# Cross-attention with residual and layer norm on eight cores: query rows and mask rows copied by DMA inside SBUF

### Which function is being tuned?

```python
# x, ctx: (32, 256, 256) f32; 16 heads of 16; mask (32, 256, 256) hides keys, the same for every query head
qs, ks, vs = (t @ w, split into heads, for (x, wq), (ctx, wk), (ctx, wv))
scores = einsum('bhqd,bhkd->bhqk', qs, ks) / sqrt(16)
scores = where(mask, -inf, scores)
attn   = einsum('bhqk,bhkd->bhqd', softmax(scores), vs)
out    = attn @ wo + x
result = layernorm(out) * gamma + beta
```

### Which lines change?

ScalarE and GpSimd wrote the mask rows of batches 1 to 3 in four copies each (two halves, two groups of heads). Now one GpSimd operation writes one copy for all three batches, ahead of `spread_lo(0)`, and three DMAs from SBUF to SBUF write the other copies; SyncE issues them ahead of the loads of `x_in`, once GpSimd is done. The query rows of `q_max` for batches 1 to 3 were copied by VectorE (batch 1) and ScalarE (batches 2 and 3); now two DMAs for each batch bring them from `q_mask`. Batch 0 is as before.

```diff
@@ SyncE @@
             load_xT(3)
+            own, beside = HALF[1], HALF[0]
+            sp.wait_ge(s_mask_too, 1)
+            sp.dma_start(q_mask[0][own, 1:B, 1, :].bitcast(F32),
+                         q_mask[0][own, 1:B, 0, :].bitcast(F32)).then_inc(s_mask_copied, 16)
+            for g in range(NG):
+                sp.dma_start(q_mask[1][beside, 1:B, g, :].bitcast(F32),
+                             q_mask[0][own, 1:B, 0, :].bitcast(F32)).then_inc(s_mask_copied, 16)
             for b in range(B):
                 sp.dma_start(x_in[b][:, :, :], ...
...
+                def copy_q(b):
+                    sp.wait_ge(s_q_mask, b + 1)
+                    if b >= 2:
+                        sp.wait_ge(s_scores, 2 * NG * (b - 1) * blocks)
+                    for half, r in enumerate(HALF):
+                        sp.dma_start(q_max[half][r, b % 2, :, :].bitcast(F32),
+                                     q_mask[half][r, b, :, :].bitcast(F32)).then_inc(s_q_copied[b], 16)
+                for b in range(1, B):
+                    copy_q(b)
@@ GpSimd @@
-            def mask_rows(half):
-                r = HALF[1 - half]
+            def mask_rows():
+                r = HALF[1]
                 pool.wait_ge(s_mask[0], 32)
-                pool.tensor_scalar(q_mask[half][r, 1, :, :], m_in[r, 0, 1, :].unsqueeze(1).to_broadcast([BK, NG, S]),
-                                   -BIG, None, ALU.mult).then_inc(s_mask_too, 1)
-                pool.wait_ge(s_mask_too, half + 1)
+                pool.tensor_scalar(q_mask[0][r, 1:B, 0, :], m_in[r, 0, 1:B, :], -BIG, None, ALU.mult).then_inc(s_mask_too, 1)
+                pool.wait_ge(s_mask_too, 1)
...
             pool.wait_ge(s_k_first_too, 1)
+            mask_rows()
             spread_lo(0, 1)
-            mask_rows(0)
-            mask_rows(1)
             spread_hi(1, 1)
@@ ScalarE @@
-                    if u in MASK_AT:            # {1: 2, 4: 3}
-                        mask_rows(MASK_AT[u])
-                    if u in COPY_AT:            # {2: 2, 3: 3}
-                        copy_q(COPY_AT[u], 0)
...
-                    if u in COPY_AT:
-                        copy_q(COPY_AT[u], 1)
@@ VectorE @@
-                    if u == 1:
-                        for half, r in enumerate(HALF):
-                            last = dve.tensor_copy(q_max[half][r, 1, :, :], q_mask[half][r, 1, :, :].bitcast(F32))
-                        last.then_inc(s_q_max_too, 1)
@@ TensorE @@
-                if b == 1:
-                    pe.wait_ge(s_mask_too, 2)
+                if b:
+                    pe.wait_ge(s_mask_copied, 48)
...
-                        if b == 1:
-                            pe.wait_ge(s_q_max_too, 1)
+                        if b:
+                            pe.wait_ge(s_q_copied[b], 32)
```

More of the change, by code:

```diff
@@ L160, in build @@
         s_q_proj, s_q_mask, s_q_max, s_q_lo = sem("s_q_proj"), sem("s_q_mask"), sem("s_q_max"), sem("s_q_lo")
-        s_q_mask_too, s_q_max_too = sem("s_q_mask_too"), sem("s_q_max_too")
+        s_q_mask_too = sem("s_q_mask_too")
+        s_q_copied = [sem(f"s_q_copied{b}") for b in range(B)]
+        s_mask_copied = sem("s_mask_copied")
         s_q_lo_zero = [sem(f"s_q_lo_zero{h}") for h in range(2)]
@@ L195, in build @@
         Q_AT = {0: 2, 1: 3}
-        MASK_AT = {1: 2, 4: 3}
         V_AT = 2
-        COPY_AT = {2: 2, 3: 3}
         block = ctx.enter_context(nc.Block())
@@ L428, in _, with first_mask_rows @@
             last.then_inc(s_beside[0], 1)
-            def mask_rows(b):
+            def first_mask_rows():
                 act.wait_ge(s_mask[0], 32)
[L433 to L437, removed]
+                r = HALF[1]
+                act.activation(q_mask[0][r, 0, :, :], m_in[r, 0, 0, :].unsqueeze(1).to_broadcast([BK, NG, S]), ACT.Copy,
+                               scale=-BIG).then_inc(s_mask_rows, 1)
             def round_k(blocks, n, p):
@@ L477, in _ @@
             round_k(1, 0, 0)
-            mask_rows(0)
+            first_mask_rows()
             round_q(0)
@@ L810, in max_first @@
                     pe.wait_ge(s_k_hi, b)
-                if b == 1:
-                    pe.wait_ge(s_mask_too, 2)
+                if b:
+                    pe.wait_ge(s_mask_copied, 48)
                 else:
-                    pe.wait_ge(s_mask_rows, max(b, 1))
+                    pe.wait_ge(s_mask_rows, 1)
                     pe.wait_ge(s_mask_first, 1)
@@ L869, in scores @@
                         pe.wait_ge(s_max_rows, u + 1)
-                        if b == 1:
-                            pe.wait_ge(s_q_max_too, 1)
+                        if b:
+                            pe.wait_ge(s_q_copied[b], 32)
                         else:
-                            pe.wait_ge(s_q_max, 2 * max(b, 1))
+                            pe.wait_ge(s_q_max, 2)
                         pe.wait_ge(s_k_lo, b + 1)
```

### What did one profiled run look like?

The page is one execution under the profiler, slowest core; times in us unless marked ns, Lnnn a source line. Parts: engine busy times, 40 slices in busy tenths (PEclk is TensorE's granted clock), DMA queues, the critical chain, the costliest instruction groups (busy, mean ns, idle before and its releaser), DMA issues.

```text
span 63.5 us, 1233 instructions; the slowest of 8 cores (62.3 to 63.5 us)
## 1 busy us (share of the span) xinstructions
PE 52.5 (83%) x381; PEld 41.4 (65%) x381; DVE 47.5 (75%) x107; ACT 40.4 (64%) x86; POOL 36.6 (58%) x58
## 2 busy tenths in 40 slices
PE   2999995599999999999996999899999999930000
PEld 2787983487997698596793795794976966600000
DVE  3688269975932999999999499599797799988000
ACT  4990063701968999999999999996669745300000
POOL 4778564999996009980019991381671898484000
PEclk9999999999999999999999999999999999998555
DMA  0686999999720000000000000002002002222500
GB/s 0 159 133 191 312 307 313 281 312 299 148 63 10 0 0 0 0 0 0 5 0 5 10 0 0 0 5 81 1 0 88 5 1 82 82 93 88 163 23 4
DMA packets 3772, 5.19 MB, mean 82 GB/s; under 512 B 432, under 2 KB 2224, under 8 KB 3760
## 3 DMA queue, kind: packets, MB, share of 16 engines
q1 hardware_dynamic: 3760, 5.05, 27.8%
HBM read 4.00 MB, written 1.05 MB: 79 GB/s over the span
## 4 chain that ended last, share of the span: by engine, by line
PE 53%; ACT 21%; DVE 11%; issue 6%; POOL 1%; DVEq 0%; POOLq 0%; ACTq 0%
PE sc L893 11%; PE sc L757 9%; PE p_w L919 8%; ACT probs L500 5%; PE sc L819 4%; PE p_v L935 4%; ACT q_mask L456 3%; PE p_w L769 3%; PE p_q L935 3%; ACT q_max L490 3%; PE p_v L793 3%; PE p_q L793 3%; ACT guess L510 2%; DVE k_hi L609 2%; ACT q_mask L435 2%
## 5 line engine op out<-in xcount | busy, mean ns | idle before, releaser
L313 POOL TENSOR_TENSOR k_hi<-kT_hi,head_rows 64x512 fp32r<-64x512 f32 x7 | 7.5, 1071 | 9.7 <-PE sc L893 8.2
L635 DVE TENSOR_REDUCE row_max<-sc 128x16 f32<-128x1024 f32 x7 | 8.6, 1225 | 1.8 <-PE sc L819 1.7
L500 ACT ACTIVATE probs<-sc 128x512 f32<-128x512 f32 x16 | 9.1, 592 | 1.2 <-PE sc L893 0.9
L313 POOL TENSOR_TENSOR k_lo<-kT_lo,head_rows 64x512 fp32r<-64x512 f32 x8 | 8.5, 1058 | 1.5 <-DVE kT_lo L588 1.0
L490 ACT ACTIVATE q_max<-sc 64x256 fp32r<-64x256 f32 x16 | 6.1, 379 | 4.4 <-PE sc L860 4.2
L757 PE MATMUL sc<-neg_max 128*128 128x256 f32 x16 | 6.5, 580 | 1.3 <-DVE neg_max L567 1.3
L819 PEld LDWEIGHTS sc<-k_hi,q_mask 128*128 128x128 f32 x32 | 4.3, 188 | 4.2 <-issue 2.7
L819 PE MATMUL sc<-k_hi,q_mask 128*128 128x256 f32 x32 | 5.8, 305 | 1.2 <-DVE q_mask L621 1.0
L359 POOL TENSOR_TENSOR rstd<-var_eps,neg_half 128x1 f32<-128x1 f32 x6 | 3.3, 551 | 6.0 <-DVE var_eps L685 5.8
L893 PE MATMUL sc<-q_mask,k_hi 128*128 128x256 f32 x32 | 6.7, 292 | 0.0
L893 PE MATMUL sc<-q_max,k_lo 128*128 128x256 f32 x32 | 6.4, 283 | 0.0
(11 more groups left out here) (88 smaller groups left out, 119.6 us busy)
## 6 DMA issues: line engine op xcount, KB each, us to landing
xT<-x_t SPq DMA_DIRECT2D x4, 256.0 KB, 6.3
x_in<-x SPq DMA_DIRECT2D x4, 256.0 KB, 7.6
out<-y SPq DMA_DIRECT2D x8, 128.0 KB, 2.5
cT<-ctx_t SPq DMA_DIRECT2D x2, 128.0 KB, 4.3
wk_sb<-wk SPq DMA_DIRECT2D x1, 256.0 KB, 4.2
wq_sb<-wq SPq DMA_DIRECT2D x1, 256.0 KB, 5.6
wv_sb<-wv SPq DMA_DIRECT2D x1, 256.0 KB, 6.5
wo_sb<-wo SPq DMA_DIRECT2D x1, 256.0 KB, 7.0
```

Source lines behind the costliest of these rows:

```text
L313: return pool.tensor_tensor(to, kT[r, :, b % PB, :].bitcast(F32).unsqueeze(2).to_broadcast([r.stop - r.start, NG, HH, BK]), head_rows[r, : ...
L500: last = act.activation(probs[u % 2][:, half * 2:half * 2 + 2, :], sc[u % 2][:, half, :].rearrange("p (c s) -> p c s", c=2), ACT.Exp, scal ...
L635: dve.tensor_reduce(row_max[u % 2][:, kb, :], sc[u % 2][:, :, :].rearrange("p h (r c) -> p (h r) c", c=BK), AX.X, ALU.max).then_inc(s_max_ ...
```

### How fast was the old version?

| | |
|---|---|
| time, median of 3 runs | 65.14 us (65.04 to 65.46) |
| profiled execution | 65.45 us, span 63.5 us on the slowest core |
| TensorE busy, share of the span | 52.5 us, 83% |
| VectorE / ScalarE / GpSimd busy | 47.5 / 40.4 / 36.6 us |
| chain that ended last | PE 53%, ACT 21%, DVE 11%, issue 6% |
| `q_max` from `q_mask` on ScalarE (L465) | 6 of 628 ns |
| mask rows on ScalarE (L435) | 5 of 629 ns |
| mean granted TensorE clock, slowest core | 0.959 |

### Faster or slower?

Run time went up by 2.4%.

The changed kernel took 66.66 us (median of 4, 66.16 to 67.08), the kernel before 65.26 us beside it (65.04 to 65.46). The ratio is 1.0244, 95% interval 1.0187 to 1.0301: slower by 1.4 us, or 2.4%. For three kernels further down (runs 2 to 4) only a median is given, since too few of their executions were free of a disturbance that shows as one die slower than the other, and the traces of runs 1 and 2 come from executions that had it.

A forecast was written before the change was run, and what follows sets the result against it. TensorE, which hardly rests from the first turned maxima to the last unit, was taken to set the time. 65.14 us plus 1.9 for the late mask fill minus 0.8 of returned waits gave 66.2 us, range 64.3 to 67.0.

The forecast's parts named there:

- the sum: Whole kernel: 65.14 us before, plus 1.9 us lost at the start, minus 0.8 us of returned TensorE waits, 66.2 us.
- late mask fill: Batch 0 start: VectorE's fill, held until GpSimd's mask operation ends, would end near 12.6 instead of 10.65, 1.9 us late.
- near 10.0: Batch 0 start: when k_hi was taken to be through and GpSimd's mask operation to begin, ending near 12.2 us.
- 2.2 us by estimate: GpSimd's mask operation for three batches: 768 elements, scaled from a 512-element fill of 1.49 us.
- its own waits, about 0.8 us: TensorE, about 12.6 to 50 us: waits of 0.63 us for exponentials and some 0.2 us before batch four's maxima return.
- With no slack behind them nearly everything moves: After the first maxima: nearly everything moves as late as the mask fill, 1.9 us.
- The transfers should be in time: Mask copies issued near 12 to 13 us, needed past 21; batch 1 q_max ready about 20.3, needed near 27.
- The fill runs beside GpSimd without being held; then the time is 64.3 us: Strongest rival, at the u8 mask fill: only returned waits remain, 64.3 us; faster by over 1% was given 0.2.

The follow-up runs named there:

- runs 2 to 4: The changed kernel with spread_lo(0) back ahead of the mask rows, 70.59 us; with spread_hi(1) behind the first neg_max, 68.29 us; with both, 71.45 us.
- runs 1 and 2: The kernel before with one GpSimd mask operation moved ahead of spread_lo(0), 65.43 us; the changed kernel with spread_lo(0) back ahead of the mask rows, 70.59 us.

### Why was the prediction right, and where its reasons were not?

The forecast was 66.2 us (64.3 to 67.0), slower by 1.1 us over 65.14; measured were 66.66 us, 1.4 us over 65.26, ratio 1.0244 (1.0187 to 1.0301). Direction and size held, the size in part by luck: the 1.9 us that the sum put on a late mask fill did not occur, and 1.2 us came there by other ways. The main cause is the new order of GpSimd's early work: its mask operation now runs ahead of the spreading of batch 0's low keys, beside VectorE's mask fill, and the spreading of batch 1's high keys (`spread_hi(1)`) now comes soon enough to run beside a short VectorE operation that TensorE waits for. This order stretches the time from TensorE's first maxima to the first turned maxima from 3.90 to 5.09 us (mean of 8 cores), +1.19 us, out of a span that grew by 1.20 us in the mean. Shown by a pair on one chip, both with batch 1's query copy left on VectorE: in the changed GpSimd order the kernel took 66.17 us (ratio 1.0106, 1.0065 to 1.0146), and with that order put back and the next spreading held until `neg_max` was written 65.03 us (0.9895, 0.9853 to 0.9936), the stretch being 4.88 and 3.82 us. Each half of the cure alone, with all copies by DMA, gave only part: with the mask operation put back behind the low keys the stretch was 4.42 us, with the next spreading held back 4.67 us, with both 3.82.

Point by point:

- *"VectorE's 64x512 mask fill falls inside GpSimd's mask operation and ends 1.9 us late, and the first maxima move by as much."* This step failed. The first maxima began at 11.24 us instead of 11.23 in the mean. One reading in it was off by itself: GpSimd's `k_hi` was through at 9.44 us (8.40 and 1.04), and near 10.0 was the end of VectorE's; from 9.44 the same reasoning gives 1.4 us. On seven of the eight cores the mask operation began at 8.78 to 9.25 us. Where GpSimd had begun first, the fill took 0.70 to 0.90 us instead of 0.41 and ended about 1 us before GpSimd's operation did; on two cores, where both waited for the mask transfer, it began first and took 0.42. The mask operation itself was sized well: 2.2 us by estimate, 2.13 to 2.46 measured.
- The neighbouring damage wasn't foreseen. The 0.3 us longer wait was on four cores followed by a granted clock of 0.50 for about 3 us (5.51 us for the stretch instead of 3.82). Over the kernels traced with this mask operation, the clock fell in this stretch on 8 of 24 cores with it ahead of the spreading of the low keys, and on none of 32 with it behind. On the other four cores of the changed kernel the negated maxima that TensorE turns, `neg_max`, 0.17 to 0.20 us on seven cores before, took 0.32 to 1.03 us, as it ran beside `spread_hi(1)`, which GpSimd now reached before it (4.49 to 4.77 us). Holding back `spread_hi(1)` alone made `neg_max` 0.17 us again on all cores and left the clock falling on three. With both cured all cores were back at 3.82. A third part is hidden in this: VectorE's read of the word that picks the branch, just ahead of `neg_max`, took 0.64 to 1.14 us instead of 0.54 to 0.55, so that `neg_max` started 0.24 us later in the mean (0.60 us on one core). The read took 0.64 us or more on all 24 cores, of three kernels, on which the first mask copy had been issued 1.3 us or more before it, and on none of the other 48; that the copies slow it is likely, but no kernel moved the copies alone.
- *"TensorE can only give back its own waits, about 0.8 us."* Right: from the first to the last turned maxima 31.87 became 31.01 us, 0.86 less, although ScalarE shed 4.7 us of work.
- *"With no slack behind them nearly everything moves."* Right, but the sum lacked two terms. From the last turned maxima to the last output projection took 8.12 us instead of 7.80 in every kernel that shed the copies, whatever its early stretch; the timeline shows VectorE's `attn` there at 0.97 instead of 0.62 us beside GpSimd's affine steps, which is a reading and was not tested. The end grew by 0.55 us; of this 0.34 is SyncE's last jump, over the code of the branch that isn't taken: 0.52 us to the next instruction instead of 0.17 on all 8 cores. It was 0.17 again in the three kernels in which that skipped code had two or six DMA issues fewer.
- *"The transfers should be in time."* Right only by a margin that the slowdown itself supplied. The batch 1 copies were issued near 21 us behind 1.3 MB of loads and the longest took up to 6.8 us to land; one profiled core waited 0.49 us. With the early stretch put right and nothing else, this wait was 2.2 to 4.1 us on every core and the kernel took 71.45 us against 65.31. With the loads then issued behind these copies it vanished, 65.58 us against 65.58.
- *"The fill runs beside GpSimd without being held; then the time is 64.3 us."* The condition was mostly true, the price not: the loss had other ways to happen. The returned waits, less 0.32 us in the last unit, were seen once GpSimd's order was cured and the late copy taken away: ratio 0.9895, a gain of 0.7 us.

The two kernels that differ only in who copies batch 1 have ratios of 1.0244 and 1.0106, each against its own runs of the kernel before (65.26 and 65.58 us). 0.34 us of the difference is the last branch; how much of the rest is the late copy in executions that weren't traced stays open.

The page "SBUF — State Buffer" of the Trainium skill, section "Who interferes with whom", says that of VectorE in its two-port modes and GpSimd the first to issue has the shared pair for the whole instruction and the other is blocked. `neg_max` agrees: it ended at 16.75 us with GpSimd's operation at 16.73. The mask fill doesn't: it ended at 10.36 us inside a GpSimd operation that ran from 8.94 to 11.40, and there the measurement decides.

### What carries over to other kernels?

When work leaves a crowded engine, look first at what its waits were worth to the one that sets the pace (here 0.86 us), and then at every small operation on that one's path which the moved work will now run beside. A 0.17 us operation held for 1 us costs as much as all the copies saved. A copy inside SBUF on a queue of bulk loads lands when they do: give it its place ahead of loads that are needed later, and recheck it whenever something in front gets faster.

### What did the runs show of the hardware?

- A GpSimd `TENSOR_SCALAR` from u8 slowed VectorE's u8 `TENSOR_SCALAR` that began inside it from 0.41 us to between 0.70 and 0.94 us, but did not hold it to its end, and left the `neg_max` of 0.17 us alone (kernel before, at 15.00 us, inside a pair that ran from 12.73 to 15.79). A GpSimd `TENSOR_TENSOR` held the same `neg_max` until it ended.
- TensorE's granted clock fell to half after a wait of 1.28 to 1.46 us for the first maxima on 9 of 12 cores over all traces, and on none of the 60 with 1.09 us or less. Three cores with 1.29 to 1.38 us kept it.
- SyncE's jump over a branch that isn't taken took 0.52 us in the four kernels with all six copies of `q_max` in the skipped part and 0.17 us in the five with fewer, the same on all 8 cores of a kernel.
- An engine's read of the one-word `one_block` took 0.62 to 1.18 us in all 88 cases that began 1.3 to 2.6 us after the first mask copy inside SBUF was issued, and 0.46 to 0.55 us in the other 272. This held for all five engines.
